# Local attention: the mask is added by VectorE as it copies the scores, instead of by mask matmuls

## What was changed

The four mask matmuls of a unit are left out, and the score matmuls write their PSUM region with the first of their two terms (`start=(z == 0)`) where they added to the mask before. VectorE now reads the scores from PSUM once, adds the mask and writes the sum to `e` in SBUF, in the order that the subtraction used; the max reads `e`, and the subtraction works in `e` in place. Two semaphores are new: `scores_begun`, for which nothing waits, and `masked`.

```diff
             def scores():
-                for j in range(4):
-                    pe.matmul(two(s_ps[:, j, 0:256]), ident_bf, window.unsqueeze(1).to_broadcast([128, 2, 128]), start=True, stop=True)
+                pe.sem_inc(sem["scores_begun"], 1)
                 for b in range(2):
...
                                     mm = pe.matmul(s_ps[32 * i:32 * i + 32, j, at:at + 64], qr[rows, z, b * SEQ + 32 * w:b * SEQ + 32 * w + 32],
-                                                   kr[rows, z, b, 32 * w:32 * w + 64], start=False, stop=True, skip_group_check=True)
+                                                   kr[rows, z, b, 32 * w:32 * w + 64], start=(z == 0), stop=(z == 1), skip_group_check=True)
                 mm.then_inc(sem["s_done"], 1)
...
             def softmax_input(u):
                 banks = s_all.rearrange("p j (b r) -> p j b r", r=64)
                 ve.wait_ge(sem["s_done"], START + u + 1)
-                ve.tensor_reduce(mx[:, :, :], banks, X_AXIS, ALU.max).then_inc(sem["max_ready"], 1)
+                bias = window.unsqueeze(1).unsqueeze(1).to_broadcast([128, 4, 2, 128])
+                ve.tensor_tensor(e[:, :, :].rearrange("p b (t j r) -> p j b t r", t=2, j=4), s_all.rearrange("p j (b t r) -> p j b t r", b=2, t=2),
+                                 bias.rearrange("p j b (t r) -> p j b t r", t=2), ALU.add).then_inc(sem["masked"], 1)
+                ve.wait_ge(sem["masked"], START + u + 1)
+                rows = e[:, :, :].rearrange("p b (k r) -> p (b k) r", r=64)
+                ve.tensor_reduce(mx[:, :, :].rearrange("p a k -> p (a k)"), rows, X_AXIS, ALU.max).then_inc(sem["max_ready"], 1)
                 ve.wait_ge(sem["max_ready"], START + u + 1)
-                ve.tensor_tensor(e[:, :, :].rearrange("p b (t j r) -> p j (b t) r", t=2, j=4), banks,
-                                 mx[:, :, :].unsqueeze(3).to_broadcast([128, 4, 4, 64]), ALU.subtract).then_inc(sem["sub_ready"], 1)
+                ve.tensor_tensor(rows, rows, mx[:, :, :].rearrange("p a k -> p (a k)").unsqueeze(2).to_broadcast([128, 16, 64]),
+                                 ALU.subtract).then_inc(sem["sub_ready"], 1)
```

More of the change, by code:

```diff
@@ L1219, in local_stage @@
             "sqq_ready", "sqk_ready", "qm_ready", "km_ready", "qa_ready", "ka_ready", "ssq_done", "ln_ready", "rn_ready",
-            "bc_done", "q_ready", "k_ready", "v_done", "v_ready", "vw_free", "vw_loaded", "values_begun", "copy_begun", "s_done", "max_ready",
+            "bc_done", "q_ready", "k_ready", "v_done", "v_ready", "vw_free", "vw_loaded", "values_begun", "scores_begun", "masked", "copy_begun", "s_done", "max_ready",
             "sub_ready", "e_ready", "t_done", "et_ready", "pv_done", "rden_ready", "on_ready", "turn_done", "ot_ready", "wo_done",
```

## The computation

```python
mask = (it < jb) | (it > jb + w) | (jb == -1)          # w = 32; 64 keys for each window
sim = jnp.einsum('bhwie,bhwje->bhwij', bq, bk2) * QK_SCALE
sim = jnp.where(mask, -jnp.finfo(sim.dtype).max, sim)
attn = jax.nn.softmax(sim, -1)
out = jnp.einsum('bhwij,bhwje->bhwie', attn, bv2)
...
for i in range(DEPTH):                                  # DEPTH = 6
    x = attn_layer(shift_tokens(x), Wqkv[i], q_scale[i], k_scale[i], Wo[i]) + x
    x = ffn_layer(shift_tokens(x), ln_g[i], ln_b[i], W1[i], b1[i], W2[i], b2[i]) + x
```

## Baseline

| | |
|---|---|
| measured time, median of 3 | 8038.73 us (8036.68 to 8059.53) |
| the profiled execution | 8045.68 us, span 8043.7 us |
| mean granted clock of TensorE | 0.895 of full speed |
| busy in the span: PE / PEld / DVE / ACT / POOL | 6654.2 / 3940.0 / 4179.5 / 3135.1 / 1480.7 us |
| 3200 to 4000 us: PE / DVE / ACT / POOL busy | 704.41 / 469.38 / 325.45 / 204.11 us of 800, granted clock 0.97 |
| mask matmuls (L1324), 768 | 115.6 us busy, 287.9 us idle before them, released by DVE's table products |
| score matmuls (L1333), 49152 | 606.8 us busy |
| max of the scores (L1647), 192 | 235.2 us busy, mean 1225 ns |

### Its profile

How to read it: one execution, slowest core, us unless ns; L and a number is a source line. 1 busy time by engine, 2 the same in 40 slices (tenths; PEclk the granted TensorE clock), 3 DMA queues, 4 the chain that set the end, 5 groups by cost and what they waited for, 6 DMA issues and landing times. The chain is left out here.

```text
span 8043.7 us, 245711 instructions
## 1 busy us (share of the span) xinstructions
PE 6654.2 (83%) x104073; PEld 3940.0 (49%) x104074; DVE 4179.5 (52%) x6555; ACT 3135.1 (39%) x5611; POOL 1480.7 (18%) x1195
## 2 busy tenths in 40 slices
PE   7997997777799889889988997998899777588676
PEld 3444664444466456546645663664566322255222
DVE  3443113444466456646645663665566367244677
ACT  4554333223333443343343434344343345322333
POOL 1222000111233133213312330331233000000111
PEclk8998997666799899999989998999999877799777
DMA  0000000000122122202212220221122000000000
GB/s 24 0 0 21 0 0 4 0 0 0 34 59 58 27 56 57 60 24 59 58 32 51 58 59 24 58 59 38 46 58 57 12 4 0 5 16 0 8 0 10
DMA packets 415654, 229.10 MB, mean 28 GB/s; under 512 B 35096, under 2 KB 408480, under 8 KB 414760
## 3 DMA queue, kind: packets, MB, share of 16 engines
q1 hardware_dynamic: 415536, 227.35, 11.2%
HBM read 33.43 MB, written 2.10 MB: 4 GB/s over the span
## 5 line engine op out<-in xcount | busy, mean ns | idle before, releaser
L1596 POOL TENSOR_TENSOR ffn_qr<-ffn_mn 128x512 f32<-128x512 f32 x384 | 479.2, 1269 | 2406.7 <-PE ffn_s_ps L1333 2370.9
L1629 DVE TENSOR_TENSOR ffn_mn<-ffn_s_ps,ffn_tab 128x1024 f32<-128x1024 f32 x768 | 885.3, 1215 | 37.9 <-ACT ffn_sq L1489 37.7
L1299 PE MATMUL ffn_s_ps<-ffn_xs,ffn_wp 128*128 (+1 forms) x1536 | 756.1, 617 | 55.9 <-ACT ffn_xs L1476 52.6
L1333 PE MATMUL ffn_s_ps<-ffn_kr,ffn_qr 32*32 32x64 f32 x49152 | 606.8, 226 | 36.3 <-issue 36.3
L389 ACT ACTIVATE attn_e<-attn_st_ps 128x512 f32<-128x512 f32 x768 | 416.9, 594 | 515.9 <-PE attn_st_ps L309 512.9
L1495 ACT ACTIVATE ffn_ot<-ffn_st_ps 128x512 f32<-128x512 f32 x384 | 228.2, 594 | 964.6 <-PE ffn_st_ps L1356 964.6
L1489 ACT ACTIVATE ffn_sq<-ffn_s_ps 128x1024 f32<-128x1024 f32 x384 | 393.3, 1024 | 533.9 <-PE ffn_s_ps L1299 533.9
L1333 PEld LDWEIGHTS ffn_s_ps<-ffn_kr,ffn_qr 32*32 32x32 f32 x49152 | 541.5, 103 | 111.0 <-issue 80.2
L1647 DVE TENSOR_REDUCE ffn_mx<-ffn_s_ps 128x16 f32<-128x1024 f32 x192 | 235.2, 1225 | 627.9 <-PE ffn_s_ps L1333 627.9
L992 PE MATMUL ffn_h_ps<-ffn_xs,ffn_w 128*128 128x512 f32 x1024 | 484.3, 620 | 33.2 <-ACT ffn_xs L1033 24.6
L1596 POOL TENSOR_TENSOR ffn_kr<-ffn_mn 128x512 f32<-128x512 f32 x384 | 481.4, 1275 | 0.3 <-DVE ffn_mn L1629 0.3
(11 more groups left out here) (258 smaller groups left out, 11646.7 us busy)
## 6 DMA issues: line engine op xcount, KB each, us to landing
ffn_vw<-ffn_vs SPq DMA_DIRECT2D x1152, 130.0 KB
ffn_vw<-ffn_vs SPq DMA_DIRECT2D x384, 65.0 KB
ffn_vw<-ffn_vs SPq DMA_DIRECT2D x384, 32.5 KB
ffn_wp<-f_wp SPq DMA_DIRECT2D x25, 384.0 KB, 3.0
ffn_w<-f_w SPq DMA_DIRECT2D x3, 2048.0 KB
ffn_wm<-f_wm SPq DMA_DIRECT2D x6, 580.5 KB, 3.7
ffn_wo<-f_wo SPq DMA_DIRECT2D x24, 128.0 KB, 2.0
x_res<-x_t SPq DMA_DIRECT2D x1, 2048.0 KB
```

The lines of the kernel that those rows point to most:

```text
L1299: mm = pe.matmul(s_ps[:, 2 * a + z, :], w_qk[:, a, z, :], xs[:, at_group(g)], start=True, stop=True)
L1333: mm = pe.matmul(s_ps[32 * i:32 * i + 32, j, at:at + 64], qr[rows, z, b * SEQ + 32 * w:b * SEQ + 32 * w + 32], kr[rows, z, b, 32 * w:32 * ...
L1596: add = pool.tensor_tensor(dst, two(mn[:, a, 0, z, :]), two(mn[:, a, 1, 1 - z, :]), ALU.add)
L1629: op = ve.tensor_tensor(both(mn[:, a, k, :, :]), both(s_ps[:, 2 * a:2 * a + 2, :]), tab[:, a, k, :, :].unsqueeze(2).to_broadcast([128, 2, ...
```

## Measured

Change in run time: -0.78%.

The changed kernel takes 7983.43 us (median of 4 runs, 7980.57 to 7991.88); the kernel before, run beside it, 8046.83 us (8036.68 to 8059.53). The ratio is 0.9922 with a 95% interval of 0.9903 to 0.9941: 63 us, 0.8% faster. The span of the profiled execution fell by 65.0 us, from 8043.7 to 7978.7 us; the granted clock was 0.893 after 0.895.

The account below looks back on a forecast made before the run. The prediction took one serial loop through PE and VectorE to bound each round; masks removed, less the little the added pass costs, gain 0.43 us in 180 rounds, 77 us off 8038.7, giving 7962 us, range 7930 to 8012.

Parts of the forecast that it names:

- What bounds the round: Local attention round, 18.12 us: one loop from PE's masks to first half of values, then VectorE's copies and table products.
- The masks: On PE ahead of the scores: without them the scores start 0.53 us earlier, and that lies on the loop.
- The pass: On VectorE: 1.23 us, 1.26 with hand-over, mostly filling idle time; a round keeps 0.28 to 0.53 us gain, taken as 0.43.
- moved all work behind the scores up by one amount: On PE: everything done behind the scores moves up by as much as the scores, 0.53 us.
- The sum: 180 looped rounds of 0.43 us give 77 us; 8038.7 less 77 gives about 7962 us.
- Max and subtraction from SBUF at about the same cost: On VectorE: both now read SBUF instead of PSUM and should cost about the same.
- The feared other side: GpSimd contention in SBUF or slower five-dimensional pass: 1.2 us more, 0.7 us a round lost, 8165 us; slower by over 0.3%: 0.07.

## Looking back

### Why the prediction was right

The main cause of the measured gain: the four mask matmuls stood in a serial loop of PE and VectorE, and their 0.53 us were on it in each round. With the masks left out and nothing put in their place the kernel took 7958.83 us against 8041.97, 83 us less, and a round of the loop, in which one unit of attention passes each step, became 17.60 instead of 18.09 us. The added pass of 1.26 us on VectorE gave back only a small part of that, since it fell into time in which VectorE waited for PE. The changed kernel has a round of 17.73 us, 0.36 less than before, and 180 looped rounds of 0.36 us are 65 us; measured were 63 us (8046.83 to 7983.43).

Point by point:

- **What bounds the round.** The prediction took the round as one loop: PE from the masks to the first half of the values, then VectorE to the end of its table products, which releases PE again. This holds. Leaving PE work out of it shortened every round; adding the pass on VectorE with the masks kept changed nothing (8045.84 against 8041.97 us, ratio 1.0007, interval 0.9997 to 1.0016).
- **The masks, forecast 0.53 us a round.** With the masks alone left out 0.49 us was measured. The work from the first matmul to the transposes of the probabilities shrank by 0.60 us (8.76 to 8.16), more than the 0.53, as the score matmuls also ran through in 3.08 instead of 3.15 us, but PE started 0.11 us later behind VectorE (1.65 instead of 1.54 us idle). The prediction had neither of the two. The late start comes from the semaphore increment that stands in front of the scores: put in front of the masks of the kernel before it made the same 1.65 us, and yet no difference to the time (ratio 1.0004), for the matmuls behind it took 0.09 us less.
- **The pass, forecast 0 to 0.25 us a round.** The prediction took 0.10, which is the difference of its 0.53 and 0.43. Measured: 0.13, as the difference of the rounds with and without the pass (17.73 and 17.60). The reason was the forecast one: VectorE's subtraction ends later, the exponential follows it, and the transposes then wait for the exponential and not only for the residual addition. With the exponential cut into two halves, and the first four transposes waiting only for the first, the round came to 17.62 us and the time to 7963.95 us.
- **Why the same pass cost nothing while the masks were kept.** The prediction moved all work behind the scores up by one amount. Measured from the end of the table products, at the median of the rounds, PE's first work behind the scores moved up by 0.47 us between the kernel with masks and pass and the changed one (5.14 to 4.67), but VectorE's pass only by 0.35 (5.25 to 4.89). With the masks kept, the exponential and the residual addition freed the transposes within about 0.01 us of each other; the 0.12 us by which VectorE's side moved up less then put the exponential last, and make up nearly all of the 0.13. The semaphore increment goes together with this delay: in the kernel before VectorE began on the scores 0.11 us after PE's next matmuls in 142 of 175 rounds, and with the increment alone added about 0.27 us after them in 130 of 174. So the increment, which cost the kernel before nothing, may well cost the changed one part of its gain. The changed kernel without it was not run, and this stays open.
- **The sum, forecast 77 us, measured 63 us.** Both terms were off to the same side, by 0.04 and 0.03 us a round, and 180 x 0.07 = 13 us. The chosen middle of 0.43 us a round was too high; the 0.36 measured lies inside the 0.28 to 0.53 that the prediction derived. The forecast time of 7962 us lies 21 us below the measured 7983.43; 14 us of that are the gain, and 8 us the base, since three runs of the kernel before had a median of 8038.73 us and four had 8046.83.
- **Max and subtraction from SBUF at about the same cost.** They do: 1220 and 1225 ns at the median, and the pass itself with its five-dimensional pattern 1225 ns.
- **The feared other side, contention with GpSimd in SBUF.** The contention is there, but it falls on GpSimd: its two additions for k took 3.54 instead of 2.50 us, while VectorE kept its times. In one round of the changed kernel they ended at 3147.17, just before VectorE began to scale k at 3147.21. That was 1.16 us after it had begun to scale q, and in the kernel before the distance was 1.15 us. With the mask added in PSUM the additions were back at 2.50 us, and the kernel was no faster (7986.32 us, round 17.75). The loss of 0.7 us a round, 8165 us, did not come.

That the room on VectorE is now used up is shown by the pass done twice: 8207.53 us, a round of 18.99 us, the full 1.26 us more.

### What to carry to other kernels

Before work is moved from one engine to another, compare not its lengths but its places: 0.53 us taken from a serial chain was worth 0.49 us a round, while 1.26 us put where the engine waited, and where the exponential behind it ended 0.67 us before its result was used, cost 0.13. The slack is spent once: it must be read again after the change, since a second pass of the same kind cost its full length. And where a step works through a whole tile of which the next engine needs only the first half to begin, cutting it in two takes it off the path, as the exponential in halves did here.

### What the runs showed of the hardware

- A subtraction on VectorE with both inputs in SBUF (`e` and the maxima) holds up a GpSimd addition that reads and writes SBUF and starts just behind it. All additions for k of the changed kernel and their lengths (min/median/max ns):

```profile
L1595 POOL TENSOR_TENSOR ffn_qr<-ffn_mn x384: 1263/1272/1287, 2105.6 to 6182.9; 128x512 f32<-128x512 f32 x192
L1595 POOL TENSOR_TENSOR ffn_kr<-ffn_mn x384: 1257/1286/2318, 2108.1 to 6186.4; 128x512 f32<-128x512 f32 x192
```

  One of the two additions of a pair goes up to 2318 ns, about 1.04 us more, while the subtraction stays at 1.22 us. With the mask added in PSUM, so that the subtraction read its large input there, the longest addition for k was 1295 ns. The additions for q, which ran beside the mask pass (one input in PSUM) and the max (one input in all), stay at 1272 ns. The Trainium skill, page "SBUF — State Buffer", section "SBUF: two separate sides", says that a VectorE operation with two SBUF inputs and a GpSimd operation that reads SBUF contend for one pair of ports, and that the one that starts first keeps it for the whole instruction. The trace agrees in the main: the subtraction started at 3143.58 and the addition at 3143.63, so 1.17 us of the subtraction were left, and the addition took about 1.04 us longer.
- A semaphore increment on PE between the wait and the first matmul put off that matmul by 0.11 us (1.54 to 1.65 us idle), and the stream of 256 small matmuls behind it was 0.09 us shorter, so that the round stayed at 18.10 against 18.09 us. The first part had been expected, the second had not. VectorE, which waits for the end of the stream, began 5.43 instead of 5.25 us behind the table products at the median, while PE's next matmuls began 5.17 instead of 5.14 us behind them.
